# Language-model tower on one core: the second block's gates looked up ahead of the first up phase, through the banks that turn the normed rows, and another order of ScalarE and VectorE around them

## The diff under test

The gate look-ups of block 1 leave the up phase of block 0. Those of channel pairs 0 to 2 go through the banks `py`, the fourth through `pm`; they stand right behind the tap look-ups of block 1, between the mix calls of block 0, and behind the transposes. The transposes of tiles 2 and 3 go to the two banks of `pf[0]` rather than to `py`. The wait for the low part of the mix weights moves from ahead of the tap look-ups of block 1 to ahead of the first mix. The row of zeros that is stored to the tap tables lies in another tile, so that the wait for its store goes from the first tanh to the first write of the normed rows. ScalarE and VectorE take their calls of the opening in another order: among others `part_lo(8)` and `part_lo(9)` move into the loop over the pairs of the up phase, the tap sums of block 2 (`add_taps`) follow one pair later, and the second of them behind the loop.

```diff
@@ -107,7 +107,7 @@
         tap_stage = [table32[:, j, :] for j in range(TAPS)]
         gate32, gate_th = (table32[:, i, :].rearrange("p (s c) -> p s c", s=2) for i in (TAPS, TAPS + 1))
         ids_bc = table32[:, TAPS + 2, :].bitcast(i32).rearrange("p (s t) -> p s t", s=4)
-        zero_row = th[0:1, 0, :]
+        zero_row = xn_t[0:1, 0, :, :].rearrange("p k t -> p (k t)").bitcast(f32)
         onehot = [xn_t[:, 1, 0:2, 0:TAPS - 1 + T], onehot1[:, :, :]]
 
         tap_halves = [tapbuf[:, j, :].bitcast(f16).rearrange("p (w c) -> p w c", w=2) for j in range(TAPS - 1)]
@@ -244,7 +244,13 @@
             return pf[g % 2][:, :, :]
 
         def gate_pair_of(n, g):
-            return (pm2 if g % 2 == 0 else py2)[:, :, :]
+            if n == 0:
+                return (pm2 if g % 2 == 0 else py2)[:, :, :]
+            return (py2 if g < TT - 1 else pm2)[:, :, :]
+
+        def turned_bank(t):
+
+            return py[t] if t < 2 else pf[0][:, t - 2, :]
 
         def u_of(n, g):
 
@@ -543,8 +549,6 @@
 
             def looked_tanh(n, g):
                 act.wait_ge(z_ready, TT * n + g + 1)
-                if n == 0 and g == 0:
-                    act.wait_ge(zero_stored, 16 * (TAPS - 1))
                 if n == 0 and g == 1:
 
                     act.wait_ge(tap_made[0], 2)
@@ -555,12 +559,15 @@
             def looked_hi(n, g):
                 act.wait_ge(h_done, TT * n + g + 1)
                 if n > 0 and g == 0:
+
                     act.wait_ge(y_ready, TT * n)
                 nc.scalar.activation(h_t[:, 0, 2 * g:2 * g + 2, :], two(u_of(n, g)), ACT.Copy).then_inc(h_hi_done, 1)
 
             def turned_hi(t):
                 act.wait_ge(xn0_turned, t + 1)
-                nc.scalar.activation(xn_t[:, 0, :, t * P:(t + 1) * P], py[t % 2].rearrange("p (k t) -> p k t", k=KD), ACT.Copy,
+                if t == 0:
+                    act.wait_ge(zero_stored, 16 * (TAPS - 1))
+                nc.scalar.activation(xn_t[:, 0, :, t * P:(t + 1) * P], turned_bank(t).rearrange("p (k t) -> p k t", k=KD), ACT.Copy,
                                      scale=S_XN).then_inc(xn_hi_done, 1)
 
             def tanh(m, t):
@@ -610,8 +617,8 @@
             looked_tanh(0, 0)
             gate_hi(1)
             part_hi(1)
+            looked_hi(0, 0)
             looked_tanh(0, 1)
-            looked_hi(0, 0)
             part_hi(2)
             looked_tanh(0, 2)
             looked_hi(0, 1)
@@ -621,8 +628,8 @@
             low_square(0)
             looked_tanh(1, 0)
             looked_hi(0, 3)
+            looked_tanh(1, 1)
             low_square(1)
-            looked_tanh(1, 1)
             part_hi(4)
             low_square(2)
             part_hi(5)
@@ -637,17 +644,17 @@
             low_square(6)
             low_square(7)
             turned_hi(2)
+            part_hi(8)
             turned_hi(3)
             looked_tanh(1, 3)
-            part_hi(8)
+            looked_hi(1, 0)
             part_hi(9)
-            looked_hi(1, 0)
             for p in range(NP):
                 quantise(0, p)
                 gelu(0, p)
                 if p < 3:
                     looked_hi(1, p + 1)
-                elif p == 4:
+                elif p == 6:
                     tanh(2, 0)
 
             def conv_and_norm(n, conv, more):
@@ -764,7 +771,7 @@
             def turned_lo(t):
                 dve.wait_ge(xn_hi_done, t + 1)
                 cols = slice(t * P, (t + 1) * P)
-                nc.vector.scalar_tensor_tensor(xn_t[:, 1, :, cols], py[t % 2].rearrange("p (k t) -> p k t", k=KD), S_XN, xn_t[:, 0, :, cols],
+                nc.vector.scalar_tensor_tensor(xn_t[:, 1, :, cols], turned_bank(t).rearrange("p (k t) -> p k t", k=KD), S_XN, xn_t[:, 0, :, cols],
                                                ALU.mult, ALU.subtract).then_inc(xn_lo_done, 1)
 
             def add_taps(m, t):
@@ -843,8 +850,8 @@
             looked_silu(0, 0)
             gate_lo(1)
             looked_gate(0, 0)
+            looked_lo(0, 0)
             looked_silu(0, 1)
-            looked_lo(0, 0)
             looked_gate(0, 1)
             part_lo(0)
             looked_silu(0, 2)
@@ -856,8 +863,10 @@
             part_lo(1)
             looked_lo(0, 3)
             looked_silu(1, 0)
+            looked_gate(1, 0)
             looked_silu(1, 1)
             part_lo(2)
+            looked_gate(1, 1)
             layer_stats(0, 0, 0)
             part_lo(3)
             layer_norm(0, 0, 0)
@@ -872,29 +881,30 @@
             layer_norm(0, 0, 2)
             part_lo(6)
             layer_stats(0, 0, 3)
+            turned_lo(2)
+            layer_norm(0, 0, 3)
             dve.wait_ge(low_reduced, 1)
             nc.vector.tensor_reduce(low_sum[:, :], pm[0][0:1, 0:LOW_QUADS], AX.X, ALU.max).then_inc(py_read, PY0)
-            turned_lo(2)
-            layer_norm(0, 0, 3)
             dve.wait_ge(py_read, PY0)
             nc.vector.tensor_scalar(low_flag[:, :], low_sum[:, :], 0.0, None, ALU.is_le).then_inc(low_known, 1)
+            looked_gate(1, 2)
             turned_lo(3)
             looked_silu(1, 3)
-            looked_gate(1, 0)
             part_lo(7)
-            part_lo(8)
-            part_lo(9)
+            looked_gate(1, 3)
             for p in range(NP):
                 act_lo(0, p)
-                if p < 3:
-                    looked_gate(1, p + 1)
-                    looked_lo(1, p)
-                elif p == 3:
-                    looked_lo(1, 3)
-                elif p == 4:
+                if p == 0:
+                    part_lo(8)
+                    looked_lo(1, 0)
+                elif p == 1:
+                    part_lo(9)
+                elif p < 5:
+                    looked_lo(1, p - 1)
+                elif p == 5:
                     add_taps(2, 0)
-                elif p == 6:
-                    add_taps(2, 1)
+
+            add_taps(2, 1)
 
             def conv_and_norm(n, slot_b, slot_n, conv, more):
                 b, m = n - 1, n + 1
@@ -1009,7 +1019,6 @@
                 first = isinstance(b, int) and b == 0
                 if first:
                     pe.wait_ge(xn_lo_done, TT)
-                    pe.wait_ge(u_done, TT * LOOKED - 1)
                     pe.wait_ge(quad_hi, WOUT_QUADS + W1_QUADS)
                     if low:
                         pe.wait_ge(quad_lo, WOUT_QUADS + W1_QUADS)
@@ -1020,8 +1029,6 @@
                     p, j = f // 2, f % 2
                     if first and j == 0 and p == 1:
                         pe.wait_ge(u_done, TT * LOOKED)
-                    if first and j == 0 and p in (1, 2, 3):
-                        look_up_gate(1, p)
                     if p >= 2 and j == 0:
                         pe.wait_ge(quant_done, NP * b + p - 1)
                     cols = slice(f * P, (f + 1) * P)
@@ -1077,13 +1084,14 @@
                         pe.wait_ge(gate_read, 4)
                     else:
                         pe.wait_ge(h_done, g - 1)
-                elif g == 0:
+                elif g < 2:
+                    pe.wait_ge(h_done, TT * n + g)
+                elif g == 2:
+
+                    pe.wait_ge(xn_lo_done, 2)
+                else:
                     pe.wait_ge(low_known, 1)
                     pe.wait_ge(h1_done, TT)
-                elif g == 1:
-                    pe.wait_ge(xn_lo_done, TT)
-                else:
-                    pe.wait_ge(h_done, TT * n + g - 1)
                 dst = gate_pair_of(n, g)
                 for i in range(2):
                     chans = slice((2 * g + i) * P, (2 * g + i + 1) * P)
@@ -1094,28 +1102,31 @@
 
             def turn_xn(t):
                 pe.wait_ge(xn_done, t + 1)
-                if t >= 2:
-                    pe.wait_ge(xn_lo_done, t - 1)
+                if t < 2:
+                    pe.wait_ge(h_done, TT + 2)
                 else:
-                    pe.wait_ge(h_done, TT)
-                turn(py[t % 2], xn[:, t % 2, :]).then_inc(xn0_turned, 1)
+                    pe.wait_ge(u_done, TT + 3)
+                turn(turned_bank(t), xn[:, t % 2, :]).then_inc(xn0_turned, 1)
 
             pe.wait_ge(onehot_made, 1 + 2 * LOOKED)
             for g in range(TT):
                 look_up(0, g)
                 look_up_gate(0, g)
-            pe.wait_ge(quad_lo, WOUT_QUADS)
             look_up(1, 0)
             look_up(1, 1)
+            look_up_gate(1, 0)
 
             pe.wait_ge(h_done, TT - 1)
+            pe.wait_ge(quad_lo, WOUT_QUADS)
             mix(0, 0)
+            look_up_gate(1, 1)
             mix(0, 1)
             turn_xn(0)
             look_up(1, 2)
             mix(0, 2)
             turn_xn(1)
             mix(0, 3)
+            look_up_gate(1, 2)
             turn_xn(2)
             look_up(1, 3)
             pe.wait_ge(low_squared, LOW_QUADS)
@@ -1124,7 +1135,7 @@
             turn_xn(3)
             pe.wait_ge(low_known, 1)
             no_low = pe.value_load(low_flag[0:1, 0:1], min_val=0, max_val=1)
-            look_up_gate(1, 0)
```

(1 more changed line is left out.)

## The computation

```python
h = rms_norm(rms_norm(emb_table[x], norm_weight) @ proj_weight.T)       # 8192 tokens, width 512, vocabulary 128
z, gate = split(layernorm(h) @ w_in.T, 2)                               # 1024 each
z = causal_depthwise_conv(z, conv_w, 4 taps) + conv_b
h = h + (silu(z) * D * silu(gate)) @ w_out.T                            # "mix"
u = layernorm(h) @ W1.T                                                 # "up", 512 -> 2048
a = gelu(clip(round(u / 0.1), -32768, 32767) * 0.1)
out = h + a @ W2.T                                                      # "down", 2048 -> 512
```

## Baseline

| | before |
|---|---|
| median of three runs | 1318.4 us |
| the profiled execution's own time | 1317.29 us |
| its span | 1315.4 us |
| PE busy | 1281.4 us (97%) |
| DVE, ACT busy | 830.5 us (63%), 602.4 us (46%) |
| share of PE in the chain that ended last | 89% |
| largest lines of PE: up, down, mix | 450.4, 444.6, 334.5 us |

### Its profile

One profiled execution on the slowest core, in us unless ns is written; L12 is line 12 of the kernel. 1 busy time (PEld: TensorE's weight loads), 2 busy tenths in 40 slices (PEclk: granted clock), 3 DMA queues, 4 the chain that ended last, 5 costly groups with the idle time before them and its releaser, 6 DMA issues.

```text
span 1315.4 us, 15878 instructions
## 1 busy us (share of the span) xinstructions
PE 1281.4 (97%) x5854; PEld 577.9 (44%) x5854; DVE 830.5 (63%) x920; ACT 602.4 (46%) x622; POOL 488.8 (37%) x499
## 2 busy tenths in 40 slices
PE   6798899999999999999999999999999999999999
PEld 2343344444444444444444444444444444444444
DVE  4677775848666675856667585766848576663321
ACT  3577427263442727254362725436272634517051
POOL 1122453544524354452525354343435444340100
PEclk9899899999999999999999999999999999999999
DMA  9723594986949497794949779495958959480200
GB/s 375 292 78 114 165 253 162 237 239 164 282 112 255 169 231 224 183 261 124 288 134 232 212 203 275 105 250 171 262 169 220 258 129 279 136 222 0 48 16 33
DMA packets 242414, 248.75 MB, mean 189 GB/s; under 512 B 190675, under 2 KB 190803, under 8 KB 240342
## 3 DMA queue, kind: packets, MB, share of 16 engines
q0 software_dynamic: 45440, 163.60, 40.2%
q1 hardware_dynamic: 196950, 84.85, 28.4%
HBM read 183.63 MB, written 19.67 MB: 155 GB/s over the span
## 4 chain that ended last, share of the span: by engine, by line
PE 89%; DMA 3%; DVE 3%; ACT 2%; issue 1%; SPq 1%; POOL 0%; DVEq 0%; ACTq 0%
PE py L1048 32%; PE pf L1030 31%; PE pm L1003 24%; DMA tap_rows<-th 1%; PE pf L1066 1%; DMA h_t<-th 1%; DVE zbuf L778 0%; DMA h_t<-n_L_tok_proj_weight_dram 0%; ACT a_t L592 0%; DMA xn_t<-act 0%; PE py L981 0%; DVE w2t L734 0%; DVE zbuf L758 0%; ACT h_t L559 0%; ACT act L601 0%
## 5 line engine op out<-in xcount | busy, mean ns | idle before, releaser
L1030 PE MATMUL pf<-xn_t,w1t 128*128 128x512 f16 x2048 | 450.4, 382 | 9.6 <-ACT a_t L592 9.6
L1048 PE MATMUL py<-w2t,a_t 128*128 128x512 f16 x2048 | 444.6, 379 | 0.0
L1003 PE MATMUL pm<-wot,h_t 128*128 128x512 f16 x1536 | 334.5, 379 | 0.0
L1030 PEld LDWEIGHTS pf<-xn_t,w1t 128*128 128x128 f16 x2048 | 201.0, 98 | 256.2 <-ACT a_t L592 12.1
L823 DVE TENSOR_TENSOR a_t<-act,a_t 128x1024 f16<-128x1024 f32 x128 | 156.3, 1224 | 246.5 <-ACT act L601 246.5
L1048 PEld LDWEIGHTS py<-w2t,a_t 128*128 128x128 f16 x2048 | 200.4, 98 | 241.6
L778 DVE TENSOR_TENSOR zbuf<-zbuf,tapbuf 128x1024 f32<-128x1024 f32 x168 | 205.7, 1225 | 74.9 <-DMA tapbuf<-tap_rows,ids 71.2
L390 POOL DMA_INDIRECT tapbuf<-tap_rows,ids x168 | 200.0, 1191 | 97.4 <-DVE zbuf L778 54.9
L1003 PEld LDWEIGHTS pm<-wot,h_t 128*128 128x128 f16 x1536 | 150.3, 98 | 181.0
L575 ACT ACTIVATE th<-zbuf 128x1024 f32<-128x1024 f32 x56 | 59.0, 1053 | 252.0 <-DVE zbuf L778 154.0
L592 ACT ACTIVATE a_t<-pf 128x1024 int16<-128x1024 f32 x128 | 130.5, 1020 | 86.4 <-PE pf L1030 86.4
(11 more groups left out here) (116 smaller groups left out, 549.9 us busy)
## 6 DMA issues: line engine op xcount, KB each, us to landing
out_dram<-out_sb SPq DMA_DIRECT2D x64, 256.0 KB, 7.2
a_t<-in_L_ffn_W_dram SPq DMA_DIRECT2D x6, 1024.0 KB, 6.1
w1t<-in_L_attn_w_in_dram SPq DMA_DIRECT2D x4, 1024.0 KB, 16.4
tapbuf<-tap_rows,ids POOLq DMA_INDIRECT x168, 6.6
h<-in_L_attn_conv_w_dram SPq DMA_DIRECT2D x1, 2048.0 KB, 12.6
a_t<-in_L_attn_w_out_dram SPq DMA_DIRECT2D x2, 1024.0 KB, 24.3
tap_rows<-w2t SPq DMA_DIRECT2D x4, 512.0 KB, 12.2
xn_t<-act SPq DMA_TRANSPOSE x120, 5.0
```

Of the source, the lines that this page charges most:

```text
L1003: mm = nc.tensor.matmul(pm[t % 2][:, :], h_t[:, s, k, t * P:(t + 1) * P], wot[:, w, k, :], start=(k == 0 and s == w), stop=(k == KI - 1 an ...
L1030: mm = nc.tensor.matmul(pf[p % 2][:, j, :], w1t[:, w, k, cols], xn_t[:, s, k, :], start=(k == 0 and w == s), stop=(k == KD - 1 and (w, s) ...
L1048: mm = nc.tensor.matmul(py[t % 2][:, :], a_t[:, s, k, tile], w2t[:, w, k, :], start=(k == 0 and s == w), stop=(k == KF - 1 and (s, w) == p ...
```

## Timing with the edit

Run time went down by 1.4%.

| | before | after |
|---|---|---|
| median | 1318.33 us (4 runs) | 1300.16 us (1297.39 to 1300.66, 4 runs) |
| ratio to before | | 0.9862, interval 0.9842 to 0.9882 |
| the profiled execution's own time | 1317.29 us | 1300.65 us |
| its span | 1315.4 us | 1298.8 us |
| PE busy | 1281.4 us (97%) | 1277.3 us (98%) |

The account below looks back on a forecast made before the run. TensorE was taken to bound the kernel, with only the opening's slack to win: 8 to 10 us before the up phase and 14 us in it, together 24 us, less 2 to 5 us, net 20 us: 1298 us, range 1292 to 1309.

Parts of the forecast that it names:

- the forecast 24 us: Start of the mix of block 1: the opening's 8 to 10 us and the up phase's 14 us together come to 24 us.
- the forecast 2 to 5 us: Mix of block 1: 2 to 5 us go back, as its third tile waits for VectorE's sums after the later add_taps.
- 9.4 us of idle time: First up phase: TensorE waits 9.4 us for ScalarE to empty `pf`; no stall expected with the gates done before.
- The wait hides: Before block 1's look-ups: the 7.88 us gap hides behind look-ups, clock gives 2.5 us more; 8 to 10 us reach the up phase.
- The up phase loses 14 us: First up phase: no stall and full clock expected, 14 us less, 9.4 us idle and 4.6 us clock.
- ScalarE in turn waited for gates computed between the pairs: First up phase: why ScalarE emptied `pf` late; with gates done before, about 3 us a pair against TensorE's 3.5.
- The strongest way to the other side: Opening: ScalarE, VectorE and two transposes waiting for `pf[0]` bring the up phase late, stalls stay, 1324 us; slower 0.03.

## Afterwards

### Why the time was as predicted, though one of its causes was not

The prediction was 1298 us (1292 to 1309 us), a gain of 20 us; measured were 1300.16 us beside 1318.33 us, a gain of 18.2 us. The main cause is the moved wait: TensorE stood for 7.9 us before the tap look-ups of block 1, for the low part of weights that only the mix behind them reads, and then began at half clock. With this one line moved in the kernel before, it took 1307.54 us beside 1318.15 us (ratio 0.9917, 10.9 us); with it put back in the changed kernel, 9.1 us of the gain were lost. The second cause is the first up phase, which lost its four stops and went from 44.88 to 27.63 us. Part of that came back as a new stop in the mix behind it.

The total came out close in part by luck. By the traces the start of that mix gained more than the forecast 24 us (25.6 us), and more than the forecast 2 to 5 us went back (6.5 us in the mix and 2.5 us behind it), 16.6 us net in the traces. And 9.4 us of idle time were put down to one cause where there were two; both went because the change also moved the second one.

- "The wait hides, and 8 to 10 us reach the start of the up phase." Right. The up phase started at 91.16 us and not at 99.47 us, 8.3 us earlier. Putting the wait back alone made it 8.5 us later. The step left out that three gate look-ups, 2.6 us, now stand ahead of the up phase; without them the start would have gained 10.9 us by this sum. The same 2.6 us left the up phase, so the total is not touched.
- "The up phase loses 14 us, its idle time and its lower clock." Right in size: it went from 44.88 to 27.63 us, of which 2.6 us are look-ups that moved out, and 14.6 us are idle time and clock. ScalarE, with a copy after each of the first three pairs of banks, took 3.9 us for each of them against 3.5 us of matmuls, and even so TensorE had no stop.
- "ScalarE in turn waited for gates computed between the pairs." This step failed, as the reason for all 9.4 us of TensorE's idle time. With the gate look-ups and products alone put back into the up phase, only 3.9 us of idle time came back, and the mix of block 1 started 5.2 us later; the time rose by 4.7 us in the ratio (0.9898 against 0.9862), with intervals that overlap. The longest stop, 4.95 us, had another cause that the profile of before showed: ScalarE's tanh on block 2's tap sums, which waited 5.08 us for VectorE. With the sums and the tanh put back alone, and the gates still ahead, TensorE stopped for 5.24 us and the up phase took 34.7 us and not 27.6 us.
- Nor was it the look-ups' place on TensorE that cost those 3.9 us. With the look-ups inside the up phase, but VectorE's gate product ahead of its subtraction for the pair, the phase had no stop, and the mix of block 1 started 0.6 us later than in the changed kernel. The price was a ring: two gelu passes on ScalarE, then a subtraction and a product on VectorE, then a copy on ScalarE in front of the next quantisation, 6.4 us for a pair of banks against 3.5 us of matmuls.
- "Together 24 us at the start of the mix of block 1." Measured 25.6 us. The 24 us add the upper end of 8 to 10 us to the 14 us.
- "2 to 5 us go back in that mix." The mechanism was right, the size was not: 6.5 us. The last tap sums ended 10.8 us into the mix, as forecast (9 to 12 us). TensorE waited 3.4 us, ahead of its third tile, for VectorE's sum for the first tile, which stood behind the tap sums, and the matmuls behind the wait took 2.9 us more, at a clock of 0.78. The prediction had counted no clock behind a new wait.
- The later place of the tap sums, which the prediction booked as a cost only, was gain and cost in one: 7.0 us less in the up phase, 6.5 us more in the mix. With both put back, the kernel took 1300.35 us beside 1318.01 us (ratio 0.9874 against 0.9862), a difference within the intervals. The stop in the mix went away there because TensorE came 7.2 us later, and the down phase started at 146.67 us against 146.00 us.
- After this mix 2.5 us more went back, of which 2.0 us are one wait of TensorE in the up phase of block 7. ScalarE stood there 14.06 us for a DMA transpose. Such waits of ScalarE are in both traces, 98.0 us in 10 waits before and 64.1 us in 6 after; before, one of 12.28 us reached TensorE in the up phase of block 8, with 0.23 us. Whether the change made the 2.0 us was not tried.
- "The strongest way to the other side: work ahead of the transposes, and transposes that wait for `pf`, bring the up phase late, 1324 us." It did not come: TensorE waited ahead of neither of the two transposes that now go to `pf`, and its largest wait between the tap look-ups of block 1 and the up phase was 1.4 us.

The parts do not simply add. The moved wait is worth 9.1 to 10.9 us, the gates 4.7 us with an interval of about the same size, the tap sums about nothing, and the two weight parts of VectorE behind its first subtraction nothing that the times show (ratio 0.9900 with them ahead as well, 0.9898 with the gates alone). The transposes through `pf`, the other place of the row of zeros and the new order of the calls ahead of the up phase were not tried alone. With only the wait moved in the kernel before, and none of these, the up phase started at 90.23 us, against 91.16 us in the changed kernel with 2.6 us more of look-ups ahead of it.

The give-back could not simply be taken away. With VectorE's sums for the first two tiles moved ahead of the tap sums, the mix ran through in 20.7 us, but the down phase behind it stopped for 5.95 us for the same engine, and the kernel took 1305.43 us (ratio 0.9932). Nor does the wait in the mix hang on how early the whole opening is done: with the wait for the weights put back, the mix started 8.5 us later, and TensorE stood for the same 3.4 us. It hangs on how much work ScalarE and VectorE still have between the last pairs of the up phase and the sum that frees the bank. In both kernels the third tile started 13.9 us into the mix, where TensorE was ready after 10.5 us.

### What to carry to other kernels

Put a wait at the first instruction that reads the data, not at the head of the group: here this alone was worth 10.9 us of 1318. Where an engine's idle time has several stops, look up the releaser of each of them two engines back before giving them one cause; the longest of four stops here had another one than the rest. And when work of a feeding engine is moved out of the way of the bottleneck engine, follow that engine through the next two phases: the work comes due there, here as 6.5 us in the mix, and as a stop of 5.95 us in the down phase when it was moved on once more.

### What the runs showed of the hardware

The clock behind a stop is not the same each time. In the kernel before, the window of the look-ups behind the 7.9 us gap shows half clock and then full clock:

```profile
56.80:62.00 5.20, 5.20 (x13) 1.90 (x14) 0.00 (x0) 0.00 (x0) 0.00 (x0) 0.50 0.58 202
62.00:66.27 4.27, 4.27 (x21) 1.90 (x20) 1.27 (x2) 3.27 (x3) 0.00 (x0) 1.00 0.00 0
```

These are the two levels, 1.2 and 2.4 GHz. The Trainium skill, page "TensorE: Matmul & The Clock Gate", section "What's actually happening", says that "the default state is throttled, and activity releases the throttle"; the two rows agree.

Behind shorter stops it went either way. In the kernel before, the 16 matmuls behind a stop of 2.80 us took 5.31 us, at a clock of 0.68; with the gates put back, those behind a stop of 2.80 us ran at full clock (48 in 10.53 us). Behind the stop of 5.24 us, with the tap sums put back, 16 matmuls took 5.26 us at 0.67, no more than behind the first of these; behind the 4.95 us in the kernel before they took 6.52 us at 0.54. So the length of a stop alone does not tell what it costs. After a stop of 3.4 us in the mix, the half mix behind it, a row of 10.52 us at full clock, took 13.47 us (clock 0.78) in the changed kernel and 11.97 us (0.88) with the wait put back. One of the changed kernel's four timed runs had a mean clock of 1.000 and took 1297.39 us; the three others had 0.997 and took 1299.67 to 1300.66 us. That one short stop more or less costs the clock may be a part of this spread, but it is not shown: with only the wait moved in the kernel before, an execution at 0.999 took 1307.66 us and one at 0.997 took 1306.20 us.
